# Feed-forward layer and second attention in one block: kinds prepared inside the last feed-forward units

**Profiler page.** One profiled execution on the slowest core, in us unless ns is written; L12 is line 12 of the kernel. 1 busy time (PEld: TensorE's weight loads), 2 busy tenths in 40 slices (PEclk: granted clock), 3 DMA queues, 4 the chain that ended last, 5 costly groups with the idle time before them and its releaser, 6 DMA issues. The chain is left out here.

```text
span 733.2 us, 14012 instructions
## 1 busy us (share of the span) xinstructions
PE 512.7 (70%) x3871; PEld 417.1 (57%) x3872; DVE 396.1 (54%) x1512; ACT 358.9 (49%) x1003; POOL 283.6 (39%) x461
## 2 busy tenths in 40 slices
PE   5678875438575865657888786731549999999950
PEld 1636673226453445434676666630139999999940
DVE  5225657399898879135465677563313344343415
ACT  3034342786999771333575666310034656565520
POOL 1512622453433331132122147676704445454540
PEclk9558987778985567766798999655769999999985
DMA  7400000000000000410000001113157777777319
GB/s 236 126 1 2 3 2 1 1 1 1 1 1 1 0 2 0 173 58 0 1 1 0 1 16 42 37 49 104 53 149 198 203 206 210 206 200 203 110 39 307
DMA packets 44144, 53.97 MB, mean 74 GB/s; under 512 B 9950, under 2 KB 28643, under 8 KB 43836
## 3 DMA queue, kind: packets, MB, share of 16 engines
q1 hardware_dynamic: 38332, 44.28, 21.0%
q0 software_dynamic: 4608, 8.54, 3.4%
q10 hardware_dynamic: 1152, 0.54, 0.2%
HBM read 41.56 MB, written 12.81 MB: 74 GB/s over the span
## 5 line engine op out<-in xcount | busy, mean ns | idle before, releaser
L1945 POOL DMA_INDIRECT ys_rows<-yo,dest x80 | 78.7, 984 | 100.3 <-POOLq L1942 87.5
L2026 ACT ACTIVATE hid<-acc,w1b 128x128 f32<-128x128 f32 x320 | 87.1, 383 | 56.9 <-ACTq L2023 56.9
L2078 PE MATMUL acc<-w_all,hid 128*128 x640 | 85.2, 281 | 2.7 <-PEq L2075 1.5
L2078 PEld LDWEIGHTS acc<-w_all,hid 128*128 128x128 f32 x640 | 77.5, 191 | 7.2 <-issue 5.2
L2067 PE MATMUL acc<-xT,w1b 128*128 128x128 f32 x640 | 80.2, 280 | 1.8 <-PEq L2063 1.7
L2067 PEld LDWEIGHTS acc<-xT,w1b 128*128 128x128 f32 x640 | 76.3, 195 | 3.1 <-issue 3.0
L1089 POOL DMA_INDIRECT xs_rows<-xr,posi x64 | 63.9, 998 | 27.8 <-issue 17.9
L907 ACT ACTIVATE signs<-act,neg_t 128x512 bf16<-128x512 f32 (+1 forms) x108 | 68.7, 640 | 8.0 <-POOL neg_t L863 4.0
L1900 DVE COPY xT<-acc 128x256 f32<-128x256 f32 x40 | 17.0, 424 | 81.3 <-DVEq L1899 81.3
L1026 PE MATMUL acc<-ident,kept 128*128 128x128 f32 x120 | 27.1, 407 | 29.4 <-DVEq L801 19.9
L1026 PEld LDWEIGHTS acc<-ident,kept 128*128 128x128 f32 x120 | 22.5, 213 | 30.6 <-DVEq L801 20.7
(11 more groups left out here) (323 smaller groups left out, 1244.4 us busy)
## 6 DMA issues: line engine op xcount, KB each, us to landing
w1b<-in_w1b SPq DMA_DIRECT2D x80, 258.0 KB
xg<-xs_rows SPq DMA_DIRECT2D x80, 66.0 KB
w_all<-in_w SPq DMA_DIRECT2D x1, 4096.0 KB, 12.2
w_all<-ys_rows SPq DMA_DIRECT2D x16, 256.0 KB, 6.1
code_r<-in_ids SPq DMA_DIRECT2D x1, 2048.0 KB, 8.2
out<-h SPq DMA_DIRECT2D x16, 128.0 KB, 3.5
ys_rows<-yo,dest POOLq DMA_INDIRECT x80
xs_rows<-xr,posi POOLq DMA_INDIRECT x64, 2.3
```

The costliest lines, as they stand in the source:

```text
L1945: nc.gpsimd.indirect_dma_start(ys_dram[:, :], bass.IndirectOffsetOnAxis(dest[:, m, n:n + 1], 0), yo[:, m, n, :], None, bounds_check=TOPK * ...
L2026: m = nc.scalar.activation(hid[:, at, c, :], acc[:, at, c * P:(c + 1) * P], ACT.Gelu, bias=w1b[:, n, FF + c:FF + c + 1])
L2078: t = nc.tensor.matmul(acc[:, at, 0:P], hid[:, at, c, :], w2_all[:, bass.ds(row // REGION, 1), c, :].rearrange("p a c -> p (a c)"), start= ...
```

**Old kernel.**

- time, median of 3 runs: 735.49 us (733.01 to 738.24)
- profiled execution: 735.13 us, span 733.2 us
- TensorE (PE) busy: 512.7 us, 70% of the span
- VectorE (DVE) busy: 396.1 us, 54%
- ScalarE (ACT) busy: 358.9 us, 49%
- GpSimd (POOL) busy: 283.6 us, 39%
- mean granted TensorE clock: 0.797

**Reference program.**

```python
def _L0_ffn_ref(x, input_patterns, process_input_weights, process_values, output_input_weights, output_patterns):
    input_acts = _gelu(jnp.einsum('bsd,nd->bsn', x, input_patterns))
    top_in_acts, top_in_idx = jax.lax.top_k(input_acts, K_INPUT)
    ...
    process_acts = _gelu(jnp.einsum('bsn,pn->bsp', input_repr, process_input_weights))
    top_p_acts, top_p_idx = jax.lax.top_k(process_acts, K_PROCESS)
    ...
    output_acts = _gelu(jnp.einsum('bsd,od->bso', agg_value, output_input_weights))
    top_o_acts, top_o_idx = jax.lax.top_k(output_acts, K_OUTPUT)
    return jnp.einsum('bsk,bskm->bsm', top_o_acts, output_patterns[top_o_idx])

def _L1_attn_ref(x, Wq, Wk, Wv, Wg, bg, A, sink, v_null):
    q, k, v, g = x @ Wq.T, x @ Wk.T, x @ Wv.T, sigmoid(x @ Wg.T + bg)
    Qc = running sum of g * q (with what the chunk before left)
    mean_s = 0.5 * (Qc.mean(-1) + k.mean(-1))
    std_s = 0.5 * (std(Qc) + std(k))
    Qn, Kn = (Qc - mean_s) / (std_s + 1e-6), (k - mean_s) / (std_s + 1e-6)
    Qg, Kg = wedge(rope(Qn)), wedge(rope(Kn))
    probs = softmax(concat([causal(Qg @ Kg.T * scale), sink]))
    return probs[..., :t] @ v + probs[..., t:] * v_null
```

**Patch.** The two blocks become one, so that engines no longer meet between them. Into the lists of feed-forward units 9 to 11 go the norm, projection and gate of the first six tiles of kinds, the first step's states, their moments and their norm. A projected tile is copied whole (query, key, value and gate, 512 columns) from PSUM to SBUF, and the gate, the gated query and the values are then made for three tiles in one instruction. The projections of the six later tiles are made in threes at steps 2 and 4. The sum of the wedge matrix is formed transposed at once, and its product is made at the start of the block. The offset of the norm of kinds moves from VectorE to GpSimd, the flag of a unit goes to the unit's own bank, and the load of the experts' second weights (`w2_all`) is issued when the last feed-forward output has been added.

```diff
-        early_weights = sb("early_weights", [P, 3328])
+        early_weights = sb("early_weights", [P, 3584])
...
+        opening = sb("opening", [P, 2 * NT * C])
+        wedgeT = sb("wedgeT", [P, C])
+        gram = sb("gram", [P, C])
+        xTb = sb("xTb", [P, 2, 3, P])
+        vrow = sb("vrow", [P, 3, 4, C])
...
+            NORM_AT = {2: 2, 4: 3}
+            GATE_AT = {1: 1, 3: 2, 5: 3}
...
+            raw = shared(0, AHEAD, 4 * C)
+            spot_x = opening[:, 0:3 * HALF * P].rearrange("p (r m l) -> p r m l", r=3, m=HALF)
+            sum_x = opening[:, 3 * HALF * P:4 * HALF * P].rearrange("p (m l) -> p m l", m=HALF)
...
+            def flip_bank(b):
+                return 6 if b < 2 else 5
+
+            def proj_bank(c):
+                if c < 3:
+                    return (7, 6, 7)[c]
+                return (7, 6, 7)[c - 3] if c < 6 else 3 + c % 3
...
+                    sp.wait_ge(s_hd, NGR)
+                    sp.dma_start(tok_id[:, :], a["tok_id"]).then_inc(s_ids, 16)
+                    sp.dma_start(w2_all[:, :, :, :], a["w2"]).then_inc(s_w2, 16)
...
-                        link(dve, s_chain, v.tensor_copy(missed_i[:, b:b + 1], bank[6][0:1, 0:1]))
+                        link(dve, s_chain, v.tensor_copy(missed_i[:, b:b + 1], banks(u)[0:1, 0, 0:1]))
...
-        early.close()
...
-            TILE_AT = {0: (3, 4, 5), 1: (6,), 2: (7,), 3: (8, 9), 4: (10,), 5: (11,)}
-            NORM_AT = {0: 1, 1: 2, 3: 3}
-            LAST_AT = {0: 1, 3: 2, 5: 3}
...
                     def kind_stats(b):
+                        dve.wait_ge(s_hd, b + 1)
+                        if b >= 2:
+                            dve.wait_ge(s_kx, 3 * (b - 1))
...
-                    def kind_gate(c):
-                        at = bank[3 + c % 2]
-                        dve.wait_ge(s_tk, c + 1)
-                        v.tensor_tensor(gate[:, c % 2, :], at[:, 3 * C:4 * C], bg_rows[:, :], ALU.add).then_inc(s_gb, 1)
-                        L(v.bn_stats(stk[:, c % 2, :], kvk[:, c % AHEAD, 0:C]))
-                        v.bn_aggr(mvk[:, c, :], stk[:, c % 2, :]).then_inc(s_ks, 1)
-
-                    def kind_gated(c):
-                        at = bank[3 + c % 2]
-                        dve.wait_ge(s_th, c + 1)
-                        v.scalar_tensor_tensor(gqk[:, c % AHEAD, :], gate[:, c % 2, :], 1.0, at[:, 0:C], ALU.add, ALU.mult).then_inc(s_gq, 1)
+                    def kind_gate(b):
+                        dve.wait_ge(s_tk, 3 * b + 3)
+                        v.tensor_tensor(kinds3(b, 3 * C, 4 * C), kinds3(b, 3 * C, 4 * C),
+                                        bg_rows[:, :].unsqueeze(1).to_broadcast([P, 3, C]), ALU.add).then_inc(s_gb, 1)
+                        for s in range(3):
+                            step(v.bn_stats(stk[:, s, :], raw[:, (3 * b + s) % AHEAD, C:2 * C]))
+                        for s in range(3):
+                            after(2 - s)
+                            v.bn_aggr(mvk[:, 3 * b + s, :], stk[:, s, :]).then_inc(s_ks, 1)
+
+                    def kind_gated(b):
+                        dve.wait_ge(s_th, b + 1)
+                        v.scalar_tensor_tensor(kinds3(b, 0, C), kinds3(b, 3 * C, 4 * C), 1.0, kinds3(b, 0, C), ALU.add, ALU.mult).then_inc(s_gq, 1)
...
+                    L(v.tensor_tensor(wedgeT[:, :], a_t[:, :], a_m[:, :], ALU.subtract))
+                    v.tensor_tensor(wedgeT[:, :], wedgeT[:, :], ident[:, :], ALU.add).then_inc(s_wd, 1)
...
+                    for u in range(UNITS - 1):
+                        mark(u + 1)
+                        if NGR <= u + 3 < 2 * NGR:
+                            largest(u + 3)
+                        check(u)
+                        if u == 9:
+                            kind_stats(0)
+                        if u == 10:
+                            kind_gate(0)
+                            kind_stats(1)
+                        take(u + 1)
+                    kind_gated(0)
+                    row_spread(0)
+                    moments(0)
+                    check(UNITS - 1)
+                    units(0)
                     step(v.tensor_copy(filled[:, :], region[:, :]))
                     step(v.tensor_scalar(eidm[:, :], eid[:, :], -float(E), None, ALU.add))
-                    after()
-                    dve.wait_ge(s_gr, 1)
-                    v.tensor_copy(gram[:, :], bank[6][:, P:2 * P]).then_inc(s_wdc, 1)
-                    kind_stats(1)
-                    for c in range(3):
-                        kind_gate(c)
-                        if c:
-                            kind_gated(c - 1)
-                    kind_gated(2)
-                    dve.wait_ge(s_ids, 16)
-                    late = (5,)
-                    for t in range(NG + 5):
+                    kind_stats(2)
+                    for t in range(1, NG + 5):
...
+                        if t in GATE_AT:
+                            kind_gate(GATE_AT[t])
...
+                        if t in GATE_AT:
+                            kind_gated(GATE_AT[t])
...
                     def kind_power(b):
                         pool.wait_ge(s_kv1, b + 1)
                         g_.tensor_tensor(rs1[:, b % 2, :], mv1[:, b % 2, :, 1], cst[:, 0:1].to_broadcast([P, 3]), ALU.pow).then_inc(s_kr, 1)
+                        pool.wait_ge(s_kr, b + 1)
+                        L(g_.tensor_tensor(nb1[:, b % 2, :], mv1[:, b % 2, :, 0], rs1[:, b % 2, :], ALU.mult))
+                        g_.tensor_scalar(nb1[:, b % 2, :], nb1[:, b % 2, :], -1.0, 0.0, ALU.mult, ALU.add).then_inc(s_kb, 1)
 
                     def kind_residual(b):
                         pool.wait_ge(s_kx, 3 * b + 3)
                         g_.tensor_tensor(hd[:, 3 * b:3 * b + 3, :], hd[:, 3 * b:3 * b + 3, :],
                                          vnull_rows[:, :].unsqueeze(1).to_broadcast([P, 3, C]), ALU.add).then_inc(s_hv, 1)
 
-                    def kind_values(c):
-                        pool.wait_ge(s_tk, c + 1)
-                        g_.tensor_tensor(kvk[:, c % AHEAD, C:2 * C], kvk[:, c % AHEAD, C:2 * C], vnull_rows[:, :], ALU.subtract).then_inc(s_vn, 1)
+                    def kind_values(b):
+                        pool.wait_ge(s_tk, 3 * b + 3)
+                        g_.tensor_tensor(kinds3(b, 2 * C, 3 * C), kinds3(b, 2 * C, 3 * C),
+                                         vnull_rows[:, :].unsqueeze(1).to_broadcast([P, 3, C]), ALU.subtract).then_inc(s_vn, 1)
...
+                        if u + 1 == UNITS:
+                            add_out(0)
+                        last_ranks(u)
                     kind_power(0)
+                    kind_residual(0)
+                    add_out(1)
+                    kind_values(0)
+                    kind_spread(0)
                     kind_power(1)
-                    kind_residual(0)
-                    for c in range(3):
-                        kind_values(c)
-                    kind_spread(0)
-                    for t in range(NG + 5):
+                    add_out(2)
+                    deviation(0)
+                    kind_residual(1)
+                    kind_power(2)
+                    kind_values(1)
+                    add_out(3)
+                    for t in range(1, NG + 5):
...
-                    def kind_kv(c):
+                        A_(xTb[:, b % 2, :, :], bank[flip_bank(b)][:, 0:3 * P].rearrange("p (s t) -> p s t", s=3), ACT.Copy).then_inc(s_kxc, 1)
+
+                    def kind_raw(c):
                         act.wait_ge(s_pj, c + 1)
-                        A_(kvk[:, c % AHEAD, :], bank[3 + c % 2][:, C:3 * C], ACT.Copy).then_inc(s_tk, 1)
-
-                    def kind_tanh(c):
-                        act.wait_ge(s_gb, c + 1)
-                        A_(gate[:, c % 2, :], gate[:, c % 2, :], ACT.Tanh, scale=0.5).then_inc(s_th, 1)
+                        A_(raw[:, c % AHEAD, :], bank[proj_bank(c)], ACT.Copy).then_inc(s_tk, 1)
+
+                    def kind_tanh(b):
+                        act.wait_ge(s_gb, b + 1)
+                        A_(kinds3(b, 3 * C, 4 * C), kinds3(b, 3 * C, 4 * C), ACT.Tanh, scale=0.5).then_inc(s_th, 1)
...
+                    keptT_copy(9)
                     expand_spots(0)
                     expand_sums(0)
                     kind_rows(0)
+                    out_copy(9)
                     kind_rowsT(0)
                     for c in range(3):
-                        kind_kv(c)
-                        if c:
-                            kind_tanh(c - 1)
-                    kind_tanh(2)
-                    for t in range(NG + 5):
+                        kind_raw(c)
+                    kind_tanh(0)
+                    keptT_copy(10)
+                    kind_rows(1)
+                    out_copy(10)
+                    value_rows(0)
+                    kind_rowsT(1)
+                    kind_raw(3)
+                    kind_raw(4)
+                    normed(0)
+                    keptT_copy(11)
+                    kind_raw(5)
```

(141 more changed lines are left out.)

636 lines of the change are left out of this document (299 added, 337 removed).

**Predicted.** A chain across engines, not one engine, was taken to bound the kernel around the change. Second states 19 us earlier and the first rotation's 1 or 2 us gave 735.5 - 20 = 715 us, range 705 to 725.

**Effect.** Change in run time: -3.1%.

The changed kernel takes 713.94 us (median of 4 runs, 710.95 to 717.95) against 734.99 us before (733.01 to 738.24). The ratio is 0.9693, 95% interval 0.9637 to 0.9749: faster by 3.1%.

A forecast was written before the change was run, and what follows sets the result against it.

The forecast's parts named there:

- VectorE's chain grows by about 4 us and the last selection ends at 297: Units 9 to 11: moments of two groups, about 1.1 us each, and a three-tile gate with moments, 1.7, delay VectorE's last selection.
- The first states wait for the gated product, and the last unit ends 13 us later: End of unit 11: first states with spread take 5 to 7 us ahead of its flag; the unit ends near 315.
- Second states 19 us earlier: Start of the attention: with first states normed and five tiles projected, second states come at 317 instead of 336.2.
- First rotation off the path, 1 or 2 us more: Start of the attention: the first rotation, before only at 340.3 us, leaves the chain, gaining 1 or 2 us more.
- Steady steps unchanged: Steady part of the attention: TensorE is busy 13.8 of 16 us and its work stays, so no gain was booked.
- The sum, 715 us: Whole kernel: later stages shift as a whole, 735.5 - 20 = 715 us; faster by over 1% had chance 0.93.
- The way to slower: Last two units stretch 35 us instead of 13, eight steady steps lose 1 us each: about 745 us; slower by over 1%, 0.03.

**Why the prediction was right, and where two of its terms were off.**

715 us was forecast and 713.9 measured. The main cause of the 21 us gained is the order of work around the border of the two stages, in two parts that the runs separate.

- **Preparing the first tiles inside the last feed-forward units: 13 to 15 us.** With all of that put back behind the last addition and the rest of the change kept, the kernel took 728.8 us; the changed kernel took 713.9, and a variant of it with only the flag's bank different took 715.2 on the same chip as the 728.8. From a common point (VectorE's reading of unit 9's flag, ahead of any preparation) to the last routing positions it took 215.4 us put back and 200.9 as changed.
- **The first rotation no longer behind the second gates and the third norm: 5 to 6 us.** With that order of VectorE restored on top of the 728.8 us kernel the time was 735.0 us, that of the kernel before. The two were timed on different chips; their ratios to the kernel before are 0.9994 (0.9959 to 1.0029) with it and 0.9929 (0.9890 to 0.9968) without, 4.8 us apart with intervals that overlap slightly. The traces give 5.6 us from unit 9's flag to the last positions, 221.0 against 215.4. In the old trace the rotation starts at 340.3 us, right behind an offset that had to wait for GpSimd; as changed it starts at 318.1, ahead of the second states.

The rest of the change shows in the traces and not in the times. With both parts undone, but whole copies, the early wedge product, the later projections in threes and one block still in place, the last positions came 221.0 us after unit 9's flag and in the old kernel 225.3, so the rest gives 4.3 us there; 3.6 of them are there by the second values. Ahead of unit 9 the same profile lost most of it again (67.2 us instead of 63.5 from unit 3's flag to unit 8's, see below), and the time was the old one. Which piece gives the 4.3 us was not separated; gates tile by tile instead of by three in the changed kernel cost nothing measurable (712.8 us against 713.9).

Point by point:

- **VectorE's chain grows by about 4 us and the last selection ends at 297: right.** The trace has 303.1, and 296.2 once the 6.9 us that this execution had lost earlier are taken off, 3.1 later than before. The moments took 1.1 us and the gate with its moments 1.4.
- **The first states wait for the gated product, and the last unit ends 13 us later: right.** States and spread ran from 303.8 to 310.6, the flag came behind them, and the last addition came 21.2 us later than before, 14.3 of them by the change. The next steps do not need the last three tiles (their moments run only at 350.4). It was not quite free: what is left of unit 11 stands between the first and the second states, 19.8 us apart against 17.4 with everything put back.
- **Second states 19 us earlier: right in place, over-credited to the overlap.** They start at 323.6 against 336.2; less the 6.9 us it is 19.5. With everything put back they were 3.7 us earlier than before, counted in the same way, so the overlap gave 16, and 14.5 by the last positions.
- **First rotation off the path, 1 or 2 us more: mis-sized.** The runs give 5 to 6 us. The prediction gave no working for this term and did not follow what stood ahead of the rotation on VectorE (gates, moments and an offset that waits for GpSimd, up to 340.3), nor that the old step 1 also held a norm and a projection that the change moves to step 2. From the second values to the third it took 19.9 us before and 13.6 after; with everything put back 13.3, and with the old order of VectorE on top 17.7, so 4.4 us of that step are the order.
- **Steady steps unchanged: nearly right.** From the variances of the first output to those of the eighth it took 111.4 us before and 113.0 after, with 89.2 and 87.7 us of TensorE busy. From the fifth values to the sixth, across the three projections of step 4, it takes 19.7 us instead of 15.9, and from the seventh to the eighth 19.9 instead of 15.4; others are shorter. These two windows show it:

```profile
core 0: us, PE busy (x) PEld busy (x) DVE busy (x) ACT busy (x) POOL busy (x), PEclk, DMA share, GB/s
366.60:478.00 111.40, 89.24 (x554) 73.87 (x552) 74.47 (x304) 66.88 (x179) 47.64 (x53) 0.87 0.05 17
```

```profile
346.30:459.30 113.00, 87.65 (x559) 72.38 (x557) 73.86 (x299) 70.33 (x182) 47.91 (x52) 0.91 0.05 16
```

- **The sum, 715 us, came out at 713.9, in part by luck.** The overlap was credited with about 4 us too much and the order of the first rotation with about 4 too little; and of what the sum left out, 4.3 us of gain by the rest of the change stand against a loss ahead of unit 9 that may be nearly as large (3.7 us, below).
- **The way to slower did not happen.** The last two units stretched by 14 us, not 35, and the steady steps lost 1.6 us in all.

The 6.9 us ahead of the changed units are lost before any of the preparation runs, nearly all from the reading of unit 3's flag to that of unit 8's (63.5 us before, 70.4 after). There TensorE's granted clock was 0.66 before and 0.57 after, and TensorE was busy 42.9 and 49.0 us with the same number of instructions. Six 512-column matmuls of unit 5, before and after:

```profile
229.30 3.31 PE L1046 MATMUL acc<-early_weights,aggT 64*128 64x512 f32 x6
```

```profile
234.01 5.49 PE L1596 MATMUL acc<-early_weights,aggT 64*128 64x512 f32 x6
```

0.55 us for one against 0.92. The clock after stayed at 0.50, which is the 1.2 GHz level, from 224 to 267 us, and the longest gap of TensorE in a unit was 1.9 to 4.2 us there; before it was at 0.53 and then 0.50 only from about 233.

How much of this belongs to the change is open. Each kernel was profiled in one execution. Six kernels with the same code in this stretch (the changed one and five variants of its later part) took 64.2, 67.1 to 67.2 (four of them) and 70.4 us, so about 3 us of the 6.9 are this execution's own; it was also the slowest of its four, 717.95 us against the median of 713.9. The 3.7 us from the old kernel's 63.5 to the usual 67.2 may be chance or the changed kernel's habit. That they are usual fits the times, 24.4 us gained inside less 3.7 lost ahead being 20.7, and the medians 21.1 apart; no run tests it. The bank of the flag is not the cause: with the flag in bank 6 again the stretch took 67.1. Nor does the mean clock order the executions (0.61 with 64.2 us, 0.65 with 67.1). The Trainium skill says in "TensorE: Matmul & The Clock Gate", part 1, that the throttled clock is the default and that activity releases it; the trace agrees in that the steady steps ran at a mean of 0.91 and this stretch with its gaps at 0.57.

**What to carry to other kernels.**

When two stages meet, list for each engine what the first instruction of the next stage needs, and put it into the idle time of the stage before, even if that delays the stage before: here the last unit ended 14 us later and the kernel was 21 us faster, since nothing soon needed its result (the moments that read it ran 27 us behind it). In a list that runs in order, a small side task that waits for a slow engine holds back everything behind it, so it goes behind the instruction that feeds the longest chain; that was worth 5 to 6 us with no work removed. Compare traces from a common point just ahead of the edit, or the clock of an earlier stretch is counted as the effect; but what is lost ahead of that point still has to be explained, and one profile of each kernel does not do it.

**What the hardware showed.**

Taking a wait away did next to nothing here, because another engine's list kept the same order. Without the waits for the last addition VectorE's moments began 7.3 us earlier, counted from unit 9's flag, and the transposes behind them only 1.1 us earlier, because the power on GpSimd stood behind that addition. The Trainium skill, "TensorE: Matmul & The Clock Gate", under "Architectural detail", calls the queues of ScalarE and VectorE strictly first in, first out, and that of GpSimd too, for each of its cores; the trace agrees, the power started 6.3 us after its input was ready (298.9 to 305.2), at the end of the addition.

The same stretch of the feed-forward units, with the same 162 matmuls, took from 63.5 to 70.4 us over eight profiled executions, one of each kernel, with a mean granted clock between 0.57 and 0.66. Six of them have the same code there and took 64.2 to 70.4. The spread is up to a third of what the change gained, and a single profile cannot tell it from an effect.
